# Mamba's y and z made channel-major, with the heads' products on column-tile pairs and a new stage order

## The diff under test

Y, z and the gate are kept channel-major, as four tiles of 128 channels by 256 rows.

- The y products have xdt (128 rows x 64 channels of one head) stationary and stream the decays, 256 columns for the first row block and 128 for the second. Two heads write the lower and the upper 64 partitions of one tile, and their products alternate.
- The transposes of y and their copies out are gone; the output product reads y directly.
- z is made in four 128-channel tiles with w_in stationary; dt has a product of its own, and its bias is added on VectorE and not on GpSimd.
- The skip with D is a per-partition scalar in the VectorE instruction that takes y out of PSUM; GpSimd's product with D is gone.
- The sum of squares is a VectorE reduction over the four tiles and a product with ones on TensorE.
- All stage orders are new. The greatest lag on TensorE is 5 instead of 4, on VectorE 6 instead of 5.

```diff
     "tensor": [
-        ("a_fc.0", 1), ("a_fc.1", 1), ("q_gather", 2), ("a_bcast", 1), ("g_pturn", 3), ("q_ffn1.0", 2), ("m_cb", 4),
-        ("m_xrow", 4), ("g_att", 3), ("a_att.0", 1), ("a_att.1", 1), ("m_y.0", 4), ("m_y.1", 4), ("a_uturn", 1),
-        ("q_ffn1.1", 2), ("a_mlp2", 1), ("m_yturn", 4), ("b_proj", 1), ("m_turn", 3), ("m_out", 4), ("b_bcast", 1),
-        ("m_z", 3), ("q_ffn2", 2), ("b_pturn", 1), ("b_res", 1), ("q_scatter", 2), ("b_att", 1), ("m_xbc_a", 3),
-        ("m_xbc_b", 3), ("m_da", 3), ("g_turn", 2), ("a_turn", 0), ("m_cum_col", 3), ("g_proj", 2), ("a_mlp1.0", 0),
-        ("g_bcast", 2), ("a_mlp1.1", 0), ("q_route", 1),
+        ("q_gather", 3), ("b_att", 2), ("m_cum_col", 5), ("q_ffn1.0", 3), ("b_res", 2), ("q_ffn1.1", 3),
+        ("a_mlp1.0", 1), ("a_mlp1.1", 1), ("m_xrow", 5), ("m_cb", 5), ("a_fc.0", 1), ("a_fc.1", 1), ("q_ffn2", 3),
+        ("a_bcast", 1), ("m_turn", 4), ("q_scatter", 3), ("m_y.0", 5), ("m_y.1", 5), ("a_att.0", 1), ("g_turn", 3),
+        ("a_att.1", 1), ("g_proj", 3), ("m_out", 5), ("g_bcast", 3), ("m_ss", 5), ("a_uturn", 1), ("m_dt", 4),
+        ("q_route", 2), ("a_mlp2", 1), ("m_z", 4), ("g_pturn", 3), ("b_proj", 1), ("m_xbc_a", 4), ("b_bcast", 1),
+        ("m_xbc_b", 4), ("m_da", 4), ("a_turn", 0), ("g_att", 3), ("b_pturn", 1),
+    ],
...
-        tz = sb("tz", [P, U, DI])
-        gz = yg = tz
+        tz = sb("tz", [P, KI, N])
+        gz = tz
         xdt = sb("xdt", [P, U, DI])
         xr = sb("xr", [P, U, DI])
-        ysq = th[:, 0:KI, :].rearrange("p (u h) n -> p u (h n)", u=U)
-        ss = sb("ss", [P, U])
+        yg = xr[:, :, :].rearrange("p u (h n) -> p (u h) n", n=N)
+        ysq = th[:, 0:KI, :]
+        yss = sb("yss", [P, N])
         ms = sb("ms", [P, U])
         rms = sb("rms", [P, U])
-        ygT = xdt[:, :, :].rearrange("p u (h n) -> p (u h) n", n=N)
...
-            def m_dt(b):
-                after(S["dt_copied"], b)
-                nc.gpsimd.tensor_tensor(dt_a[:], dt_raw[:], c_dt[:, :, :].rearrange("p u h -> p (u h)"),
-                                        ALU.add).then_inc(S["dt_a_ready"], 1)
...
-                after(S["xdt_ready"], b)
-                for u in range(U):
-                    last = nc.gpsimd.tensor_tensor(xr[:, u, :].rearrange("p (h d) -> p h d", h=NH),
-                                                   xr[:, u, :].rearrange("p (h d) -> p h d", h=NH),
-                                                   d_row[:, :, None].to_broadcast([P, NH, HD]), ALU.mult)
-                last.then_inc(S["dx_ready"], 1)
 
             def m_rms(b):
-                ready(S["ss_ready"], b)
-
-                nc.gpsimd.tensor_scalar(ms[:], ss[:], 1.0 / DI, 4.0 * EPS, ALU.mult, ALU.add)\
-                    .then_inc(S["rms_ready"], 1)
-                after(S["rms_ready"], nth(b, 2, 1))
+                after(S["ms_ready"], b)
                 nc.gpsimd.tensor_tensor(rms[:], ms[:], power[:], ALU.pow).then_inc(S["rms_ready"], 1)
...
             def m_z(b):
-                for u in range(U):
-                    act.wait_ge(S["z_ps"], nth(b, 3, u + 1))
-                    last = nc.scalar.copy(dt_raw[:, u * NH:(u + 1) * NH], (M1, M0)[u][:, D:D + NH])
-                    if u == U - 1:
-                        last.then_inc(S["dt_copied"], 1)
-                    nc.scalar.activation(tz[:, u, 0:D], (M1, M0)[u][:, 0:D], ACT.Tanh, scale=0.5)\
+                for i, ps in enumerate((M0, M2)):
+                    act.wait_ge(S["z_ps"], nth(b, 2, i + 1))
+                    nc.scalar.activation(tz[:, 2 * i:2 * i + 2, :], two(ps), ACT.Tanh, scale=0.5)\
                         .then_inc(S["tz_ready"], 1)
-                act.wait_ge(S["z_ps"], nth(b, 3, 3))
-                nc.scalar.activation(tz[:, :, D:], two(M2), ACT.Tanh, scale=0.5).then_inc(S["tz_ready"], 1)
...
             def m_gated(b):
-                for u in range(U):
-                    act.wait_ge(S["yg_ready"], nth(b, 2, u + 1))
-                    last = nc.scalar.activation(ysq[:, u, :], yg[:, u, :], ACT.Square, accum_out=ss[:, u:u + 1])
-                last.then_inc(S["ss_ready"], 1)
-
-            def m_yturn(b):
-                for i, ps in ((1, M0), (2, M1)):
-                    act.wait_ge(S["yT_ps"], nth(b, 2, i))
-                    last = nc.scalar.copy(ygT[:, 2 * i - 2:2 * i, :], two(ps))
-                last.then_inc(S["yT_ready"], 1)
+                act.wait_ge(S["yg_ready"], nth(b, 2, 2))
+                nc.scalar.activation(ysq, yg, ACT.Square).then_inc(S["sq_ready"], 1)
 
...
+            def m_dt(b):
+
+                v.wait_ge(S["dt_ps"], b)
+                nc.vector.tensor_tensor(dt_a[:], M1[:, 0:U * NH], c_dt[:, :, :].rearrange("p u h -> p (u h)"), ALU.add)\
+                    .then_inc(S["dt_a_ready"], 1)
+
             def m_gate(b):
 
-                for i, (cols, z) in enumerate(((tz[:, 0, 0:D], M1[:, 0:D]), (tz[:, 1, 0:D], M0[:, 0:D]),
-                                               (tz[:, :, D:], two(M2)))):
-                    v.wait_ge(S["tz_ready"], nth(b, 3, i + 1))
-                    nc.vector.scalar_tensor_tensor(out=cols, in0=cols, scalar=1.0, in1=z, op0=ALU.add,
+                for i, ps in enumerate((M0, M2)):
+                    v.wait_ge(S["tz_ready"], nth(b, 2, i + 1))
+                    cols = gz[:, 2 * i:2 * i + 2, :]
+                    nc.vector.scalar_tensor_tensor(out=cols, in0=cols, scalar=1.0, in1=two(ps), op0=ALU.add,
                                                    op1=ALU.mult).then_inc(S["gz_ready"], 1)
 
             def m_mix(b, i):
@@ -1111,19 +1091,33 @@
                 nc.vector.tensor_tensor(dec[:], dec[:], c_b.to_broadcast([P, NH, c_b.shape[-1]]), ALU.mult)\
                     .then_inc(S["mix_ready"], 1)
 
-            def m_y(b, u):
-
-                v.wait_ge(S["dx_ready"], b)
-                v.wait_ge(S["y_ps"], nth(b, 2, u + 1))
-                nc.vector.tensor_tensor(xr[:, u, :], (M1, M2)[u][:, :], xr[:, u, :], ALU.add)\
-                    .then_inc(S["ysum"], 1)
-                v.wait_ge(S["ysum"], nth(b, 2, u + 1))
-                nc.vector.tensor_tensor(yg[:, u, :], xr[:, u, :], gz[:, u, :], ALU.mult)\
-                    .then_inc(S["yg_ready"], 1)
+            def m_y(b, i):
+
+                v.wait_ge(S["y_ps"], nth(b, 2, i + 1))
+                for k in (2 * i, 2 * i + 1):
+                    last = nc.vector.scalar_tensor_tensor(out=yg[:, k, :], in0=xc[:, k, :], scalar=d_col[:, k:k + 1],
+                                                          in1=two((M1, M2)[i])[:, k - 2 * i, :], op0=ALU.mult,
+                                                          op1=ALU.add)
+                last.then_inc(S["ysum"], 1)
+                v.wait_ge(S["ysum"], nth(b, 2, i + 1))
+                half = yg[:, 2 * i:2 * i + 2, :]
+                nc.vector.tensor_tensor(half, half, gz[:, 2 * i:2 * i + 2, :], ALU.mult).then_inc(S["yg_ready"], 1)
+
+            def m_sq(b):
+
+                v.wait_ge(S["sq_ready"], b)
+                nc.vector.tensor_reduce(yss[:], ysq.rearrange("p k n -> p n k"), AX_X, ALU.add)\
+                    .then_inc(S["yss_ready"], 1)
+
+            def m_ms(b):
+
+                v.wait_ge(S["ss_ps"], b)
+                nc.vector.tensor_scalar(ms[:], M1[:, 0:U], 1.0 / DI, 4.0 * EPS, ALU.mult, ALU.add)\
+                    .then_inc(S["ms_ready"], 1)
 
...
             def m_xbc_a(b):
-                pe.wait_ge(S["gz_ready"], nth(b, 3, 1))
+                pe.wait_ge(S["dt_a_ready"], b)
                 xbc_tile(M1, N, 4).then_inc(S["xbc_ps"], 1)
-                pe.wait_ge(S["gz_ready"], nth(b, 3, 3))
+                pe.wait_ge(S["gz_ready"], nth(b, 2, 2))
                 xbc_tile(M2, 0, 0)
                 xbc_tile(M2, N, 1).then_inc(S["xbc_ps"], 1)
 
             def m_xbc_b(b):
+                pe.wait_ge(S["gz_ready"], nth(b, 2, 1))
                 xbc_tile(M0, 0, 2)
                 xbc_tile(M0, N, 3).then_inc(S["xbc_ps"], 1)
 
+            def m_dt(b):
+
+                pe.wait_ge(S["m_xT"], b)
+                before(pe, S["ms_ready"], b)
+                for u in range(U):
+                    for c in range(KD):
+                        last = nc.tensor.matmul(M1[:, u * NH:(u + 1) * NH], xT["m"][:, c, u * P:(u + 1) * P],
+                                                w_in[:, c, DT0:DT0 + NH], start=(c == 0), stop=(c == KD - 1))
+                last.then_inc(S["dt_ps"], 1)
+
             def m_z(b):
 
                 pe.wait_ge(S["m_xT"], b)
-                for u in range(U):
-                    for c in range(KD):
-                        last = nc.tensor.matmul((M1, M0)[u][:, 0:D + NH], xT["m"][:, c, u * P:(u + 1) * P],
-                                                w_in[:, c, Z0:Z0 + D + NH], start=(c == 0), stop=(c == KD - 1))
+                for i, ps in enumerate((M0, M2)):
+                    if i:
+                        before(pe, S["x4_ready"], b)
+                    for k in (2 * i, 2 * i + 1):
```

(133 more changed lines are left out.)

1 line of the change is left out of this document (removed).

## The program it belongs to

```python
zxbcdt = x @ W_in                      # z 512, xBC 640, dt 8
xBC = silu(conv4(xBC) + conv_b);  xh, B, C = split(xBC)   # 512, 64, 64
dt = softplus(dt + dt_bias);  A_cum = cumsum(dt * A)
xdt = xh * dt[..., None]
Y = einsum('ln,sn,hls,shp->lhp', C, B, tril(exp(A_cum_l - A_cum_s)), xdt)
Y = (Y + xh * D[:, None]).reshape(L, 512)
Y = Y * silu(z)
Y = Y * rsqrt(mean(Y * Y, -1) + eps) * norm_w
out = Y @ W_out @ W_lin + b_lin
```

## Baseline

| | |
|---|---|
| median of 3 runs | 4077.21 us (4076.45 to 4078.79) |
| profiled execution, its time | 4076.81 us |
| profiled execution, its span | 4075.0 us |
| TensorE (PE) busy | 3816.6 us, 94% |
| TensorE weight loads (PEld, beside PE) | 3371.5 us, 83% |
| VectorE (DVE) busy | 2971.8 us, 73% |
| ScalarE (ACT) busy | 2457.7 us, 60% |
| GpSimd (POOL) busy | 1308.7 us, 32% |

### Profiler output for the unedited kernel

How to read it: one execution, slowest core, us unless ns; L and a number is a source line. 1 busy time by engine, 2 the same in 40 slices (tenths; PEclk the granted TensorE clock), 3 DMA queues, 4 the chain that set the end, 5 groups by cost and what they waited for, 6 DMA issues and landing times.

```text
span 4075.0 us, 65950 instructions
## 1 busy us (share of the span) xinstructions
PE 3816.6 (94%) x21784; PEld 3371.5 (83%) x21784; DVE 2971.8 (73%) x7987; ACT 2457.7 (60%) x5762; POOL 1308.7 (32%) x2073
## 2 busy tenths in 40 slices
PE   3799999999999999999999999999999999999985
PEld 2578888888888888888888888888888888888874
DVE  2467777777777777777777777777777777777764
ACT  1256656666666666665665666666666566566653
POOL 0033333333333333333333333333333333333332
PEclk8899999999999999999999999999999999999986
DMA  3000010010010010011001001001001000100100
GB/s 91 11 28 26 34 36 23 31 36 23 31 36 23 31 36 25 30 36 36 23 31 36 23 31 36 23 31 36 23 31 36 33 24 34 36 23 31 37 16 26
DMA packets 73631, 126.81 MB, mean 31 GB/s; under 512 B 9600, under 2 KB 64256, under 8 KB 65408
## 3 DMA queue, kind: packets, MB, share of 16 engines
q1 hardware_dynamic: 73600, 126.42, 9.1%
HBM read 109.10 MB, written 17.30 MB: 31 GB/s over the span
## 4 chain that ended last, share of the span: by engine, by line
PE 71%; POOL 11%; issue 6%; DVE 6%; ACT 4%; POOLq 1%; DMA 0%; DVEq 0%; ACTq 0%
PE A L1185 11%; PE M L1386 9%; PE Q L1302 6%; PE A L1174 6%; PE A L1223 6%; PE M L1403 6%; PE A L1205 5%; POOL dt_w L564 5%; PE A L1232 3%; PE M L1341 3%; PE Q L1232 3%; PE Q L1270 3%; PE M L1375 2%; PE A L1215 1%; PE Q L1291 1%
## 5 line engine op out<-in xcount | busy, mean ns | idle before, releaser
L595 POOL TENSOR_TENSOR xdt<-xr,dt 128x1024 f32<-128x1024 f32 x64 | 226.3, 3536 | 1182.3 <-ACT xr L793 1182.3
L1185 PE MATMUL A<-w_fc,o1T 128*128 128x256 f32 (+1 forms) x2048 | 460.9, 383 | 45.6 <-ACT o1T L632 45.6
L1185 PEld LDWEIGHTS A<-w_fc,o1T 128*128 128x128 f32 x2048 | 383.4, 190 | 112.8 <-ACT o1T L632 61.3
L804 ACT ACTIVATE dec<-cumB,cumcol 128x256 f32<-128x256 f32 (+1 forms) x1024 | 367.7, 451 | 12.0 <-issue 12.0
L1386 PEld LDWEIGHTS M<-xdt,dec 128*128 128x128 f32 x3072 | 364.4, 197 | 11.7 <-issue 7.3
L1386 PE MATMUL M<-xdt,dec 128*128 128x64 f32 x3072 | 362.1, 280 | 7.3 <-POOL xdt L595 6.2
L675 ACT ACTIVATE o2T<-A,c_mlp 128x256 f32<-128x256 f32 x128 | 53.7, 470 | 453.8 <-PE A L1223 453.8
L1067 DVE SCALAR_TENSOR_TENSOR acc<-M,w_conv,acc 128x255 f32<-128x255 f32 (+2 forms) x768 | 315.6, 473 | 0.2 <-ACT acc L747 0.2
L1321 PE MATMUL M<-xT_m,w_in 128*128 128x256 f32 x1280 | 287.0, 380 | 0.5 <-DVE tz L1103 0.5
L1321 PEld LDWEIGHTS M<-xT_m,w_in 128*128 128x128 f32 x1280 | 243.8, 191 | 33.2 <-DVE tz L1103 0.9
L1302 PE MATMUL Q<-selT,w_up 128*128 128x128 f32 x2048 | 262.3, 283 | 0.3 <-ACT selT L735 0.3
(11 more groups left out here) (240 smaller groups left out, 9158.6 us busy)
## 6 DMA issues: line engine op xcount, KB each, us to landing
cumB<-cum_dram SPq DMA_DIRECT2D x64, 1024.0 KB, 4.7
x_in<-in_x SPq DMA_DIRECT2D x64, 256.0 KB, 2.8
x<-in_x SPq DMA_DIRECT2D x64, 256.0 KB, 5.0
out<-x3b SPq DMA_DIRECT2D x64, 256.0 KB, 2.2
w_mlp<-in_L_gnn_mlp_w SPq DMA_DIRECT2D x2, 512.0 KB, 5.5
w_fc<-in_L_gnn_W_fc SPq DMA_DIRECT2D x2, 512.0 KB, 6.2
w_up<-in_L_ffn_w SPq DMA_DIRECT2D x1, 1024.0 KB, 10.0
w_down<-in_L_ffn_w SPq DMA_DIRECT2D x1, 1024.0 KB, 10.9
```

What stands on the lines that cost most here:

```text
L804: last = nc.scalar.activation(dec[:, h, :], columns[:, h, :], ACT.Relu, bias=cumcol[:, i, h:h + 1], scale=-1.0)
L1185: last = nc.tensor.matmul(rows1(half, u, 2), o1T[:, k, u * P:(u + 1) * P], w_fc[:, k, half, 0:D + 2 * i], start=(k == 0), stop=(k == KH - 1))
```

## Timing with the edit

| | before | after |
|---|---|---|
| median | 4077.71 us (4076.45 to 4078.79) | 3888.89 us (3886.94 to 3890.09) |
| span of the profiled execution | 4075.0 us | 3886.2 us |
| one turn in the steady state | 60.29 us | 57.17 us |
| TensorE idle in such a turn | 1.65 us | 0.83 us |

What follows compares the result with a forecast made beforehand. TensorE was taken as the bound. With pairs running together its instructions sum to -2.5 us a turn (-160 us); 45 us were given back for waits and ends, giving 3960 us, range 3915 to 4095.

Steps and rivals of the forecast that it cites:

- TensorE sets the time, so the sum is over its instructions: Whole kernel: TensorE busy 3816.6 us of the span, 59.6 us per batch element, repeating idle small (69.0 and 45.6 us).
- The heads of a pair stream side by side: Y products: two heads on different column halves stream together, 2.8 us a turn instead of 5.6 in series; before, 5.66.
- Transposes out, small products in: TensorE: transposes of y go, 1.07 us a turn; separate dt product and sum over channels add 1.4 us.
- The sum of -2.5 us a turn, -160 us: TensorE's net change if pairs run together, taken as likelier; in series +0.3 us a turn (+20 us).
- The give-back of 45 us: Waits and ends: longer waits with 57 us a turn and an order one turn deeper at the ends cost 45 us.
- The way to the other side: Y products: fp32 halves don't overlap, small products are pure addition, deeper order costs; about 4100 us; slower by over 0.2%: 0.28.

## Afterwards

### Why the prediction was right in its mechanism and wrong in its size

**TensorE sets the time, so the sum is over its instructions: right.** In the steady state it was busy for 58.65 of 60.29 us before and for 56.35 of 57.18 us after.

**The heads of a pair stream side by side: right, and the main cause.** The y products went from 5.30 to 2.96 us a turn. With products that write all 128 partitions and so cannot share the array, but the same count and the same streams (half of y is then wrong), the kernel took 4017.2 us; with the same loop order and two heads side by side it took 3887.5. So 130 us of the gain of 189 are the sharing. The prediction had 2.8 us for the new products, near the 2.96, but in part by luck: its paces of 224 and 128 ns are span means, above the 216 and 109 ns of a steady turn, and this made up for most of the first pair's longer start and the gap before the next group, which it left out. It had 5.66 us for the old products, which is too much: that is busy time over the whole span, 362.1 us over 64. It holds the end of each group, which overlaps the start of the next (5.47 us busy against 5.30 from start to start), and the last turns at a lower clock (10.5 us for the last group, at a granted clock of 0.50). So the difference between old and new was taken 0.5 us a turn too large.

**Transposes out, small products in: right.** The prediction had -1.07 us a turn for the transposes of y that go and +1.4 us for the separate dt product and the sum over channels that come in. By the distances between starts the transposes took 1.09 us a turn; the dt product takes 0.89 and the sum over channels 0.50. In the kernel whose products take the full width, TensorE's work per turn is the same as before within 0.1 us (58.57 against 58.65), which shows that without the sharing the new data flow gives TensorE nothing.

**The sum of -2.5 us a turn, -160 us: near.** TensorE's busy time fell by 2.30 us a turn and by 147.7 us in all.

**The give-back of 45 us: the step that failed.** To the sum the prediction added 45 us back, as waits would get longer with a shorter turn and the ends, one turn deeper, would cost more. The ends did cost more, by 11 us. But the idle time of TensorE in a turn went from 1.65 to 0.83 us, 53 us the other way. Of the two repeated waits, 69.0 us for the normalised rows became 7.8 and 45.6 us for o1T, the output of the first graph network's first MLP, became 3.7. That is for the most part the work of the new stage order, as the next paragraph shows; the prediction had read the two waits, took them as small and priced the order only as one turn deeper. Together, -147.7 us of work and -53 us of idle time against +11 us at the ends give about -189 us. Without the give-back the sum would have stood at 3917 us, 28 us above the measured time. The low end of the range, 3915 us, left no room for waits that get shorter, while the change named a new order outright.

**What the order does was shown by putting the old one back.** With the old order and the new stages fitted into it, the kernel took 4155.8 us, and TensorE was idle for 4.24 us a turn. The two waits came back, 49.4 us for the normalised rows and 45.5 us for o1T, though ScalarE and GpSimd had the lighter work of the new data flow. Two more were new. Without the transposes of y, TensorE waited 0.93 us a turn for o2T, the output of the second MLP. The wait for u, the output of the first attention, 1.70 us a turn, came from the pairs themselves: the y products used to cover the time in which u is made, and with full-width products in the old order that wait was gone and the kernel took only 56 us more (4211.3 us), where the same step costs 130 us in the new order. So the fear behind the give-back was right for the old order. The new one has other work between the attention products and the transposes of u (the second attention's projection, the output product), and the wait for u is 0.49 us; over the whole span it is 40.4 us there, with or without the sharing. How much of the 4155.8 us is due to where the three new stages were put in the old order stays open, as no second placing was tried, and so does what the new order would be worth with the old data flow. Open too is what made the ends 11 us longer: with the old order back they took 213 us in pairs, but in full width 223 us against 224 in the new order.

**The way to the other side, that fp32 pairs run in series and the time is about 4100 us, fell.** Even with the eight products of one half all ahead of those of the other the kernel took only 36 us more than in pairs, as the engine starts the other half's products ahead of their place.

### What to carry to other kernels

When output tiles are half the array wide, put two of them on its two column halves: the stationary operand is then the 64-column one, and the wide operand streams. Although the wide streams double the columns, the pairs took 2.96 us here where the old form, at 110 ns an instruction of only 64 columns, took 5.30. Then look at what the shortened stage had been covering: in the old order 1.70 of the 2.5 us that the pairs saved became a wait for another engine, so a data flow that takes time off the bounding engine needs its stages ordered anew. When you price such a change, price the order too, from the waits that repeat in every turn, and take the cost of a group from a steady turn and not from the span's total.

### What the runs showed of the hardware that was not expected

- TensorE starts matmuls ahead of their place in the program when they use the other column half: with the halves grouped eight by eight, the ninth matrix instruction started 6 ns after the fifth and ahead of three others, and 4, 8, 8, 8 and 4 instructions started in successive stretches of 0.71 us. The Trainium skill ("TensorE: Matmul & The Clock Gate", Part 3) has matmuls strictly in program order at start and end; the starts here, by their column counts, were not, and the measurement decides.
- A matrix instruction that streams 1 or 8 columns costs as much as one with 64, each with a 128x128 weight load: by busy time over count 126 and 130 ns against 118 ns, and by the distance between starts in a steady turn 111 or 112 ns for all three (109 ns with 128 columns). That the weight load sets this pace is argued, not shown.
- Fp32 pairs hold the pace of a single stream in each half, 216 ns for 256 columns and 109 ns for 128, with weight loads of 139 ns each (197 ns in the kernel before, with 128 columns of weights) hidden beside them.
